# A fused language-model layer on one core: six token groups, a started TensorE, and the experts' evictions dealt over three engines

**Profile.** The page is one execution under the profiler, slowest core; times in us unless marked ns, Lnnn a source line. Parts: engine busy times, 40 slices in busy tenths (PEclk is TensorE's granted clock), DMA queues, the critical chain, the costliest instruction groups (busy, mean ns, idle before and its releaser), DMA issues.

```text
span 149.2 us, 5018 instructions
## 1 busy us (share of the span) xinstructions
PE 118.6 (79%) x2093; PEld 100.6 (67%) x2093; DVE 105.4 (71%) x350; ACT 81.2 (54%) x160; POOL 52.7 (35%) x58
## 2 busy tenths in 40 slices
PE   0015898898898999989999997798869998769930
PEld 0001552797787889889999986797658776569820
DVE  0761217528957999988699899979954576985880
ACT  3104208618769389977599789666421400039730
POOL 4577777877777877775000000000000000000030
PEclk9999999999999999997799999559999999999998
DMA  3851111211112112213002000404225900000027
GB/s 80 301 182 53 35 53 53 59 53 55 46 46 57 55 57 75 53 40 86 2 7 75 4 0 5 144 0 126 68 60 165 422 15 0 4 0 0 4 70 211
DMA packets 9318, 10.53 MB, mean 71 GB/s; under 512 B 1424, under 2 KB 7824, under 8 KB 9040
## 3 DMA queue, kind: packets, MB, share of 16 engines
q1 hardware_dynamic: 7760, 7.11, 15.0%
q0 software_dynamic: 1536, 3.10, 7.3%
HBM read 7.11 MB, written 3.15 MB: 69 GB/s over the span
## 4 chain that ended last, share of the span: by engine, by line
PE 41%; DVE 23%; ACT 19%; issue 9%; DMA 4%; DVEq 0%; SPq 0%; ACTq 0%
ACT Qx L441 6%; PE bank L688 6%; PE bank L653 5%; ACT Px L470 4%; PE bank L696 4%; PE bank L655 4%; PE bank L654 4%; DMA x_scratch<-x 3%; PE bank L677 2%; PE bank L942 2%; PE bank L955 2%; ACT embT L390 2%; PE bank L715 2%; PE bank L701 2%; DMA edge_sb<-edge 1%
## 5 line engine op out<-in xcount | busy, mean ns | idle before, releaser
L350 POOL DMA_INDIRECT emb<-emb,idx_all x48 | 48.8, 1016 | 17.6 <-issue 14.0
L382 POOL TENSOR_TENSOR res<-res,h2s 128x512 f32<-128x512 f32 x1 | 1.3, 1259 | 73.8 <-ACT res L644 73.8
L696 PE MATMUL bank<-w_hi 128*128 128x128 f16 x223 | 17.4, 219 | 0.9 <-DVE rinv L1449 0.5
L688 PE MATMUL bank<-w_sb,embT 128*128 128x128 f32 x96 | 16.5, 315 | 1.1 <-ACT embT L390 0.6
L688 PEld LDWEIGHTS bank<-w_sb,embT 128*128 128x128 f32 x96 | 14.5, 223 | 2.7 <-ACT embT L390 1.0
L696 PEld LDWEIGHTS bank<-w_hi 128*128 128x128 f16 x223 | 13.9, 100 | 2.0 <-DVE rinv L1449 0.7
L441 ACT ACTIVATE Qx<-QT,c_sb 128x512 f16<-128x512 f16 (+1 forms) x16 | 13.9, 929 | 0.5 <-DVE QT L1193 0.5
L390 ACT ACTIVATE embT<-bank 128x384 f32<-128x384 f32 x13 | 6.4, 490 | 13.4 <-PE bank L677 13.4
L470 ACT ACTIVATE Px<-PT,of_slot 128x1024 f16<-128x1024 f16 (+1 forms) x14 | 12.8, 966 | 0.0
L653 PE MATMUL bank<-KT_hi,Qx 128*128 128x16 f16 x128 | 10.2, 170 | 1.7 <-ACT Qx L441 1.7
L653 PE MATMUL bank<-V_hi,Px 128*128 128x17 f16 x128 | 10.3, 171 | 1.5 <-DVE Px L1235 1.5
(11 more groups left out here) (194 smaller groups left out, 350.8 us busy)
## 6 DMA issues: line engine op xcount, KB each, us to landing
x2s<-x_scratch SPq DMA_DIRECT2D x1, 1024.0 KB, 4.8
h2s<-h_scratch SPq DMA_DIRECT2D x1, 1024.0 KB, 8.0
out<-res SPq DMA_DIRECT2D x4, 256.0 KB, 2.6
emb<-emb,idx_all POOLq DMA_INDIRECT x48, 2.5
h_scratch<-h SPq DMA_DIRECT2D x3, 256.0 KB, 2.3
x_scratch<-x SPq DMA_DIRECT2D x3, 256.0 KB, 2.8
exp_sb<-experts SPq DMA_DIRECT2D x1, 512.0 KB, 5.8
w_sb<-weights SPq DMA_DIRECT2D x1, 454.0 KB, 3.6
```

The costliest lines, as they stand in the source:

```text
L350: pool.indirect_dma_start(emb[:, j % 8, n, :], None, tables[n], bass.IndirectOffsetOnAxis(ap=idx_all[:, j, n:n + 1], axis=0), bounds_check ...
L688: ins = pe.matmul(g.h[:, i * D:(i + 1) * D], embT[:, j % TPS, n * D:(n + 1) * D], w_sb[:, W_PROJ + n * D:W_PROJ + (n + 1) * D], start=Fals ...
L696: pe.matmul(bank[spare][:, 0:P], w_h[0][:, 0:P], w_h[0][:, 0:P], start=True, stop=True)
```

**Old kernel.**

| what | us |
|---|---|
| median of 3 runs | 152.19 (152.09 to 152.78) |
| profiled execution, its own time | 151.14 |
| its span | 149.2 |
| PE busy, PEld busy | 118.6, 100.6 |
| DVE busy, ACT busy, POOL busy | 105.4, 81.2, 52.7 |

**Task.**

```python
combined = concat([embed(x, emb_2), embed(x, emb_3), embed(x, emb_4)])   # three gathers per token
h = combined @ proj_w.T + proj_b                                         # [16, 128, 128]
h = h + attention(layernorm(h))     # over the 16 sequences at each position, 8 heads of 16, rotary
z = layernorm(h)
gates = exp(sinkhorn(log(clip(z @ gate_weight)), 8 iterations))          # over tokens and 8 experts
vals, idx = top_k(gates.T, 16)                                           # each expert takes 16 of 128 tokens
h = h + scatter(idx, vals * (z[idx] @ experts))
```

**Modification.** Tiles go in six groups of 2, 3, 3, 3, 3 and 2, with new PSUM banks and a new instruction order on every engine. TensorE begins with products of a tile of zeros, and more filler products stand between early steps. The rotation's twelve products of one weight follow one another, interleaved over four bands of 32 rows, and no longer wait for the turned biases. Scores and weighted values write each result's columns twice. The loads back from DRAM go by group. In the experts' stage every chunk has banks of its own; copies out of PSUM are dealt anew over ScalarE and VectorE, and GpSimd adds the residual of two chunks instead of one.

```diff
-        N_GROUPS = 5
+        N_GROUPS = 6
+            Group(0, 0, 2, 0, ...), Group(1, 2, 3, 1, ...), Group(2, 5, 3, 2, ...),
+            Group(3, 8, 3, 3, ...), Group(4, 11, 3, 4, ...), Group(5, 14, 2, 5, ...),
...
+                if 1 <= g.k < N_GROUPS - 1:
+                    load_x2s(GROUPS[g.k - 1])
+                    load_h2s(GROUPS[g.k - 1])
+            load_x2s(GROUPS[N_GROUPS - 2])
+            load_x2s(GROUPS[N_GROUPS - 1])
...
-            def rope(n, j):
-                rows, w0 = slice(32 * j, 32 * j + 32), (W_Q, W_K)[n] - W_V
-                product(bank[ROPE_BANK[n][j]][:, :], ...).then_inc(rope_mm, 1)
+            def rope(n):
+                for of_w, of_rope in ((0, 0), (0, 1), (1, 0)):
+                    for j in range(4):
+                        rows = slice(32 * j, 32 * j + 32)
+                        ins = pe.matmul(bank[ROPE_BANK[n][j]][:, :], w_h[of_w][rows, w0:w0 + D],
+                                        rope_h[rows, of_rope, :, :], ...)
...
-                    ins = product(g.s[:, s * T:(s + 1) * T],
+                    ins = product(g.s_twice[:, s * T:(s + 2) * T].rearrange("p (r t) -> p r t", r=2),
                                   [Qx[:, part, s, :, :].rearrange("p g t -> p (g t)") for part in range(2)],
-                                  [KT[part][:, s, :] for part in range(2)])
+                                  [KT[part][:, s, :].unsqueeze(1).to_broadcast([P, 2, T]) for part in range(2)])
...
+            pe.wait_ge(warm_ready, 1)
+            warm(72)
             pe.wait_ge(w_lo, 1)
             pe.wait_ge(rope_in, 16)
             pe.wait_ge(c_in, 16)
-            turn_b_rot()
-            rope(0, 0)
-            turn(0)
-            pe.wait_ge(brotT_lo, 1)
-            rope(0, 1)
+            rope(0)
+            warm(26)
+            turn(0)
+            warm(6)
+            pe.wait_ge(rope_lo, 1)
+            turn_b_rot()
+            warm(10)
+            turn(1)
+            warm(6)
+            project(GROUPS[0], 0)
+            project(GROUPS[0], 1)
+            pe.wait_ge(brotT_lo, 1)
+            rope(1)
...
+            copy_xg(1, 1)
+            copy_xg(1, 0)
+            copy_xg(0, 1)
+            copy_onehotT(0)
+            copy_onehotT(1)
+            copy_yT(0)
...
+            copy_y(3)
+            copy_onehotT(3)
+            finish(1)
...
+            one_hot(1)
+            one_hot(0)
+            one_hot(2)
+            copy_xg(0, 0)
+            one_hot(3)
+            sum_gates()
+            copy_yT(1)
+            copy_xg(3, 0)
+            copy_xg(2, 0)
+            copy_y(0)
+            low_y(0)
...
+            finish(2)
+            finish(3)
```

More of the change, by code:

```diff
@@ L256, in lm_layer, with sems @@
             sem(n) for n in ("scaled_ready", "rowsumB_done", "top_step", "m_ready", "later_done"))
[L257 to L262, removed]
+        slot_ready, wg_ready, slotT_done = (
+            sem(n) for n in ("slot_ready", "wg_ready", "slotT_done"))
+        def sems(name):
+            return [sem(f"{name}{c}") for c in range(T // 4)]
+        onehot_made, ohT_done, ohT_copied, yT_done, y_done, y_lo, scat_done, gated = (
+            sem(n) for n in ("onehot_made", "ohT_done", "ohT_copied", "yT_done", "y_done", "y_lo", "scat_done", "gated"))
+        xg_done = [sem("xg_hi_done"), sem("xg_lo_done")]
+        xg_copied = [sems("xg_hi_copied"), sems("xg_lo_copied")]
+        yT_copied, y_hi = sems("yT_copied"), sems("y_hi")
+        ONEHOT, GATHERED, TURNED, APPLIED, Y_TURNED, SCATTERED, OHT, Y_LOW, GATED = (
+            (2, 1, 3, 4), ((2, 1, 4, 3), (2, 1, 3, 4)), (2, 1, 3, 4), (2, 1, 3, 4), (1, 2, 3, 4),
+            (1, 2, 3, 4), (1, 2, 3, 4), (1, 2, 3, 4), (1, 2, 0, 0))
         res_ready = [sem(f"res{c}_ready") for c in range(T // 4)]
@@ L270, in lm_layer @@
         NCH = T // CHUNK
-        Y_BANK = (4, 2)
-        SCAT_BANK = (5, 0, 1, 5)
-        ON_ACT = 1
+        GATHER_BANK = ((5, 7, 1, 7), (4, 4, 0, 6))
+        TURN_BANK = (2, 6, 4, 7)
+        EXPERT_BANK = (5, 3, 0, 2)
+        Y_BANK = (5, 7, 0, 6)
+        SCAT_BANK = (1, 4, 2, 3)
+        GATE_BANK = 1
         TOP_RECIPROCAL = 3
@@ L290, in __init__ @@
                 self.pv = [bank[b] for b in pv]
+                self.s_twice = bank[s]
         GROUPS = [
[L293 to L302, removed]
-        ]
-        EMB_BANK = (0, 0, 0, 1, 3, 1, 6, 2, 7, 1, 7, 3, 2, 5, 5, 1)
-        ROPE_BANK = ((5, 2, 3, 4), (7, 6, 5, 2))
-        BROT_BANK = 2
+            Group(0, 0, 2, 0, h=3, xt=2, q=5, key=0, v=3, s=6,
+                  p=2, pv=(3,), at=4, wo=6, x2=5),
+            Group(1, 2, 3, 1, h=3, xt=0, q=6, key=4, v=3, s=0,
+                  p=5, pv=(3,), at=5, wo=2, x2=3),
+            Group(2, 5, 3, 2, h=7, xt=2, q=0, key=6, v=5, s=6,
+                  p=6, pv=(1,), at=4, wo=0, x2=3),
+            Group(3, 8, 3, 3, h=4, xt=0, q=1, key=0, v=1, s=5,
+                  p=7, pv=(5,), at=5, wo=2, x2=5),
+            Group(4, 11, 3, 4, h=7, xt=5, q=0, key=2, v=1, s=6,
+                  p=3, pv=(5,), at=4, wo=3, x2=1),
+            Group(5, 14, 2, 5, h=2, xt=5, q=1, key=6, v=4, s=0,
+                  p=5, pv=(7,), at=1, wo=1, x2=2),
+        ]
+        EMB_BANK = (4, 1, 5, 6, 2, 0, 4, 1, 5, 3, 7, 1, 4, 4, 4, 5)
+        ROPE_BANK = ((6, 0, 5, 7), (2, 6, 1, 0))
+        BROT_BANK = 6
         block = ctx.enter_context(nc.Block())
@@ L323, in _, with load_x2s, load_h2s @@
             sp.dma_start(exp_sb[:, :, :], experts).then_inc(exp_in, 16)
+            def load_x2s(g):
+                rows = slice(g.first * P, (g.first + g.n) * P)
+                sp.wait_ge(x2_stored, 16 * (g.k + 1))
+                sp.dma_start(x2s[g.seqs, :, :], x2_dram[rows, :].rearrange("(s t) d -> s t d", t=T)).then_inc(x2s_in, 16)
+            def load_h2s(g):
+                rows = slice(g.first * P, (g.first + g.n) * P)
+                sp.wait_ge(h2_stored, 16 * (g.k + 1))
+                sp.dma_start(h2s[g.seqs, :, :], h2_dram[rows, :].rearrange("(s t) d -> s t d", t=T)).then_inc(h2s_in, 16)
             for g in GROUPS:
@@ L378, in _ @@
             pool.tensor_copy(ident_h[:, :], ident).then_inc(split_done, 1)
[L379 to L382, removed]
+            pool.wait_ge(h2s_in, 16 * N_GROUPS)
+            for c in (0, 1):
+                pool.wait_ge(gated, GATED[c])
+                rows = slice(c * CHUNK, (c + 1) * CHUNK)
+                pool.tensor_tensor(res[:, rows, :], res[:, rows, :], h2s[:, rows, :], ALU.add).then_inc(res_ready[c], 1)
         @block.scalar
@@ L531, in _ @@
-            guess_rstd(ln_h, GROUPS[1])
-            copy_experts()
-            apply_h(GROUPS[1], 0)
+            mask_q(GROUPS[0], 2)
+            take_k(GROUPS[0])
+            copy_h(GROUPS[1])
+            guess_rstd(ln_h, GROUPS[1])
+            exps(GROUPS[0])
+            embed(5)
+            take_p(GROUPS[0])
+            take_v(GROUPS[0])
             copy_xnT(GROUPS[1])
-            exps(GROUPS[0])
-            take_p(GROUPS[0])
+            mask_p(GROUPS[0], 2)
+            take_q(GROUPS[1])
@@ L537, in _ @@
             embed(7)
-            take_q(GROUPS[1])
-            mask_p(GROUPS[0], 0)
             take_k(GROUPS[1])
-            embed(8)
-            mask_q(GROUPS[1], 3)
+            copy_h(GROUPS[2])
+            guess_rstd(ln_h, GROUPS[2])
+            take_v(GROUPS[1])
+            apply_h(GROUPS[2], 0)
+            exps(GROUPS[1])
+            copy_xnT(GROUPS[2])
+            take_p(GROUPS[1])
             embed(9)
-            mask_p(GROUPS[0], 3)
+            mask_p(GROUPS[1], 1)
+            take_q(GROUPS[2])
@@ new lines, in _ @@
+            mask_q(GROUPS[2], 1)
+            take_v(GROUPS[2])
+            guess_rstd(ln_h, GROUPS[3])
+            guess_rstd(ln_h2, GROUPS[0])
+            embed(11)
+            apply_h(GROUPS[3], 0)
+            exps(GROUPS[2])
+            copy_xnT(GROUPS[3])
+            take_p(GROUPS[2])
+            take_attnT(GROUPS[1])
+            embed(12)
+            mask_p(GROUPS[2], 3)
+            take_q(GROUPS[3])
+            mask_p(GROUPS[2], 1)
+            copy_x2T(GROUPS[0])
+            take_k(GROUPS[3])
@@ L593, in _ @@
+            copy_x2T(GROUPS[1])
             take_v(GROUPS[4])
+            guess_rstd(ln_h, GROUPS[5])
+            apply_h2(GROUPS[2], 0)
+            take_attnT(GROUPS[3])
+            apply_h(GROUPS[5], 0)
             exps(GROUPS[4])
-            take_attnT(GROUPS[3])
+            copy_xnT(GROUPS[5])
             take_p(GROUPS[4])
-            apply_h2(GROUPS[2], 0)
-            mask_p(GROUPS[4], 3)
-            copy_x2T(GROUPS[1])
+            mask_p(GROUPS[4], 2)
+            take_q(GROUPS[5])
@@ L600, in _ @@
+            take_k(GROUPS[5])
+            guess_rstd(ln_h2, GROUPS[3])
+            mask_q(GROUPS[5], 1)
             copy_x2T(GROUPS[2])
-            guess_rstd(ln_h2, GROUPS[3])
+            apply_h2(GROUPS[3], 0)
+            take_v(GROUPS[5])
+            exps(GROUPS[5])
+            take_p(GROUPS[5])
```

(247 more changed lines are left out.)

512 lines of the change are left out of this document (203 added, 309 removed).

**Forecast.** Waiting bounds the kernel to about 34 us, then throughput (VectorE, weight loads) to about 111, then normalisation, routing and experts. Terms -4 +2 -1 -0.5 -1 = -4.5 us give 147.7 us, 8 in 10 between 143.5 and 152.5.

**Effect.** New time over old: 0.9485, so faster.

| what | us |
|---|---|
| median of 4 runs | 145.79 (143.69 to 146.29) |
| kernel before, same chip | 152.26 (152.09 to 152.78) |
| ratio | 0.9485, 95% interval 0.9385 to 0.9585 |
| profiled execution, its own time; its span | 146.29; 144.4 |
| PE busy, PEld busy | 119.7, 106.5 |

The ratio compares fast runs only, here two of the four (143.69 and 145.33 us), which is why it is lower than 145.79 / 152.26, and the profiled execution is the slowest of the four.

The account below looks back on a forecast made before the run.

Parts of the forecast that it names:

- The start, -4 us: Pipeline entry: group 0's chain some 5 us earlier, group 1's last tile about 4 us earlier; 4 us credited, not 9.
- TensorE has been running: At the start: given as one reason why group 0's chain should come some 5 us earlier; no separate size.
- The rival: Gathers and saturated VectorE swallow the early start, and the sixth group adds 3 us: 155 us; slower given 0.18.
- The sixth group, +2 us: Pipeline middle: 96 more rotated products, 2.5 us on TensorE and as much on VectorE, partly hidden; 2 us charged.
- The doubled columns, -1 us: Pipeline middle: duplicated columns hold the clock up, at 0.58 from 95 to 101 us; 1 us of 2.5 lost credited.
- The drain, -0.5 us: Pipeline end: the 3.78 us wait for the store of x2 stays; a group of three stores less, saving 0.5 us.
- The routing, left alone: Normalisation and routing, after the pipeline and before the experts: the change leaves them alone; no term.
- The experts, -1 us: Experts' stage, 131.10 to 145.03 us: evictions get banks of their own, VectorE still carries most; 1 us saved.

**Why the prediction was right, and which sizes were wrong.**

The forecast was 147.7 us, between 143.5 and 152.5; 145.79 was measured, against 152.26 before. The main cause is that the pipeline of groups ends earlier: the last rows are normalised at 106.0 us instead of 111.1. Four measured steps add up to those 5.1 us, each by that same point in the traces. The times come from several chips, so the ratios to the kernel before, measured on the same chip, compare better:

- With the new groups, the packed rotation and the new experts' stage, but with neither zeros nor doubled columns and with x2 and h2 loaded back whole, it is at 108.8: -2.3 us. Most of that is lost again up to the experts; that kernel took 149.60 us, a ratio of 0.9886. How the 2.3 us divide between groups and rotation was not measured.
- The loads by group bring it to 107.5: -1.3 us, and save another 2.0 us up to the experts. That kernel took 145.41 us, a ratio of 0.9561, so this is the largest of the four steps in time. (The two kernels differ in the order of the rotation's bands too, which left that stage as it was.)
- The doubled columns bring it to 103.2: -4.3 us in the traces, 142.44 us and 0.9417 in time. The traced execution without them lay 1.3 us above its kernel's median, so the traces make this step too large by about as much. By themselves, in the old kernel, they took 1.8% off (by the medians 152.64 to 149.41 us). They work by TensorE's clock. With them alone the old kernel runs at a granted clock of 1.00 where it had 0.83, 0.91 and 0.58 between 65 and 101 us.
- The zeros give 2.8 us back, at 106.0: with them the kernel took 145.79 and 145.84 us, ratios of 0.9485 and 0.9604.

That the sum came within 2 us is in part luck. The loads by group had no term in it and the doubled columns a term too small, while the zeros, counted as a help, cost time.

Point by point:

**The start, -4 us.** The direction was right, and part of the reason. Group 0's rows reach TensorE 6.2 us earlier (I said some 5). I gave as reasons the order, and that TensorE has been running. The trace shows a third that I had not seen in the diff: twelve products of 32 rows each, on four bands, take 0.8 us, and 5.1 us when a product of 128 rows stands between them. The Trainium skill's page "TensorEngine Tiling (Array Packing)", under "Key Properties", says that different tiles can run weight loads and products in parallel; these traces agree. The bands overlap even when each one's three products come in a row (0.78 us).

I credited 4 us because group 0's earlier start and the smaller group 1 fall into the same wait, and the gathers stay as they are. That was right: the chain follows the gathers up to 51.2 us, and of the 6.2 us 3.6 are left at the last softmax. The rival, that the gathers swallow the start, holds in the old kernel: packed there alone, the rotation brings group 0 forward by 4.5 us and the time changes by 0.3%, within its uncertainty. A late start costs the new groups dearly: with the bands kept apart group 0 came 9.7 us later than in the changed kernel and 3.7 us later than before, the time was 151.92 us, and the gain was gone. What the 6.2 us are worth to the new groups was not measured by itself.

**TensorE has been running.** That it begins with products of zeros was counted as a help to the start. This step failed. The zeros do speed the first products up, and group 0 comes 1.8 us earlier with them; but without them the kernel was 3.4 us faster by the medians (0.7 to 1.9 points by the ratios), and with single columns 2.4 us faster (145.41 instead of 147.83 us). In both traces of the changed kernel the eleventh tile's last gather lands 3.9 to 4.4 us after its start, and without zeros 2.6 at most, by the turn that waits for it; the store ahead of the last normalisation lands later as well (the rows that wait for it come 4.1 to 4.2 us after it was issued, without zeros 2.7), and the clock falls to 0.58 just after (without zeros it does so at 88 to 92 us). Why the zeros shift these was not tried, and stays open.

**The sixth group, +2 us.** I charged its extra products and small operations. From group 0's rows at TensorE to the last softmax the time grew from 70.1 to 72.7 us, +2.6 us, although the doubled columns work in that stretch. With neither zeros nor doubled columns it was 72.7 us as well; with doubled columns and no zeros 69.5. The forecast of +2 is borne out so far, but the cost was not isolated, since the early rows wait for gathers in the same stretch. VectorE's busy time rose from 105.4 to 111.5 us.

**The doubled columns, -1 us.** They were to hold the clock up. The mechanism was right, the size too small by a factor of two to three: 3.0 us without the zeros (1.4 points by the ratios), 2.0 us with them (1.7 to 2.9 points), and 1.8% in the old kernel. I had priced one stretch of 6 us at 0.58. The clock fell in several, and where TensorE is full it then gets less done: at 55 to 65 us without zeros it was full with single columns at 0.83 and with doubled ones at 1.00, and VectorE was busy 8.08 and 9.15 of 10 us.

**The drain, -0.5 us.** I expected the wait for the store of x2 to stay and a smaller group to store less. From the last softmax to the last normalised row 14.5 us became 13.0, more than I gave, and no run isolates it; the wait for the store did not shrink (3.78 to 4.08).

**The routing, left alone.** It took 1.2 us longer, from the last normalised row to the experts 21.2 us instead of 20.0, with the clock at 0.58 between 107 and 111 us. The change does not leave it alone: the loads by group end in it, and the forecast gave them no term. With the new groups but whole loads this stretch took 22.1 us, with loads by group 20.1, and the kernel 149.60 and 145.41 us. Against the old kernel, which loads whole, the loads by group do not shorten the stretch; they keep the new groups' lead from being lost in it.

**The experts, -1 us.** I expected banks of their own to help while VectorE still carries most copies. 13.93 us became 12.68, so -1.25. VectorE still carries them, 11.4 us of the 12.7.

**What to carry to other kernels.**

Before adding engine work that computes nothing, ask whether it keeps up a clock that the profile shows falling where that engine is the bound: the doubled columns did so and paid, the zeros at a start that waits for transfers anyway cost 2.4 to 3.4 us. Give every part of a diff a term of its own, even if it is a guess: the loads by group had none and were worth 3.3 points. A gain at the head of a pipeline counts only for what is left at its last stage, so compare the same milestone in the traces, stage by stage. And undo a part in the trace as well as in the code: the run that changed only the order of the bands left the stage as it was, and only the timeline told.

**What the runs showed of the hardware that had not been expected.**

- Products of 32 rows on different bands overlap in any order of issue: twelve of 512 columns in 0.76 to 0.82 us, against 5.1 us with a product of 128 rows after each. At the lower rate, without zeros, the twelve took about 1.5 us.
- Writing 32 columns instead of 16 (34 instead of 17) left the products' mean duration almost as it was (170 to 176 ns and 171 to 178 ns), but, alone in the old kernel, kept the granted clock at 1.00 in stretches where it had been 0.83, 0.91 and 0.58.
- A gather for a tile, by the median 2.6 us from issue to landing, took 3.9 to 4.4 us in three traces of kernels with zeros, behind a store of h2 issued 0.4 to 0.8 us ahead of it. In the trace without zeros the store was issued 0.9 us ahead and the same gather took 2.6 us at most. So it is not shown that the store delays it.
